# Step 0 of a top-p graph layer: candidate rule, place of two search points, and order of normalisation changed

## The diff under test

Four things change, all in step 0 or ahead of it.

- The second search point is worked out by ScalarE behind the Sign pass of the first, as step 1 does it, and the third by VectorE at the start of its choice; GpSimd keeps only the column sums and starts them earlier.
- The six passes stand behind copies 0 to 5 and no longer behind 0, 1, 2, 3, 5 and 6.
- The rule that takes the upper end itself as the cut compares the missing mass with 0.8 of the candidates times the guessed point, and no longer with 0.6 of them times the upper end.
- ScalarE normalises part g + 1 in group g, and VectorE puts off the low parts of the groups by one part.

```diff
-NEAR = 0.6
+NEAR = (0.8, 0.6)
-PASS_AT = ((0, 1, 2, 3, 5, 6), (0, 1, 2, 3, 4, 5, 6, 7))
+PASS_AT = ((0, 1, 2, 3, 4, 5), (0, 1, 2, 3, 4, 5, 6, 7))
...
-            def newton(u, b, e):
...
-            pool.wait_ge(q_done, NGROUP)
+            pool.wait_ge(wq_full, 1)
+            pool.wait_ge(affine_ready, PARTS)
             add_columns(0, range(NPIECE))
...
+            for u in range(1, T):
+                add_columns(u, range(NPIECE))
...
             for g in range(NGROUP):
-                if g % 2 == 0 and g // 2 + 1 < PARTS:
-                    normalise(g // 2 + 1)
+                if g + 1 < PARTS:
+                    normalise(g + 1)
...
+                    q.mark(act.activation(next1, root, ACT.Identity, scale=-2 * P_NUC / DENSITY, bias=point0))
...
-                    if s == 0 and e and k % 2 == 0:
-                        act.wait_ge(point_set, t + 1)
...
-                    if s and k % 2 and e < 2:
+                    if k % 2 and e < POINTS[s] - 1:
                         log_next = (next1, next2)[e]
                         point = points[:, b, e + 1:e + 2]
+                        aim = 2 + e if s else 5
                         act.wait_ge(passes_done, done + 1)
-                        q(act.activation(left, signs[:, b, e:e + 1], ACT.Identity, scale=0.5, bias=fixed[:, 2 + e:3 + e]))
+                        q(act.activation(left, signs[:, b, e:e + 1], ACT.Identity, scale=0.5, bias=fixed[:, aim:aim + 1]))
                         q(act.activation(gain, left, ACT.Identity, scale=points[:, b, e:e + 1], bias=relus[:, b, e:e + 1]))
-                        if e == 0:
+                        if e == 0 and s:
                             q.mark(act.activation(next2, gain, ACT.Identity, scale=rate, bias=next2))
                         q(act.activation(left, gain, ACT.Identity, scale=rate, bias=log_next))
                         q(act.activation(left, left, ACT.Relu, scale=-1.0, bias=fixed[:, 4:5]))
...
-                if k:
-                    for g in range((k - 1) * NGROUP // PARTS, k * NGROUP // PARTS):
-                        group_low(0, g)
-            for g in range((PARTS - 1) * NGROUP // PARTS, NGROUP):
+                if k >= 2:
+                    group_low(0, k - 2)
+            for g in range(PARTS - 2, NGROUP):
                 group_low(0, g)
...
+                def newton(b, q):
+                    near, excess, grow = points[:, b, 1:2], at_points[:, 0, 1:2], points[:, b, 2:3]
+                    q(v.scalar_tensor_tensor(out=way, in0=near, scalar=AIMS[0][1], in1=excess, op0=ALU.mult, op1=ALU.add))
+                    q(v.tensor_scalar(way, way, rates[:, b:b + 1], 1.0, ALU.mult, ALU.add))
+                    q(v.tensor_scalar(way, way, 0.0, 2.0, ALU.max, ALU.min))
+                    q(v.scalar_tensor_tensor(out=way, in0=way, scalar=0.5, in1=way, op0=ALU.mult, op1=ALU.mult))
+                    q(v.tensor_scalar(way, way, 0.5, near, ALU.add, ALU.mult))
+                    q.mark(v.tensor_scalar(grow, way, BELOW_1, None, ALU.min))
...
-                    v.tensor_scalar(new[:, 0:1], hi[:, 0:1], 0.9995, point, ALU.mult, ALU.min)
-                    q(v.scalar_tensor_tensor(out=spare, in0=hi[:, 0:1], scalar=NEAR * 8 * ROUNDS_OF_8[s], in1=hi[:, 1:2],
+                    q(v.tensor_scalar(new[:, 0:1], hi[:, 0:1], 0.9995, point, ALU.mult, ALU.min))
+                    least_left = hi[:, 0:1] if s else new[:, 0:1]
+                    q(v.scalar_tensor_tensor(out=spare, in0=least_left, scalar=NEAR[s] * 8 * ROUNDS_OF_8[s], in1=hi[:, 1:2],
                                              op0=ALU.mult, op1=ALU.add))
...
-                    if s == 0:
-                        dve.wait_ge(search_done, t + 1)
-                    else:
-                        dve.wait_ge(passes_done, passed(t, 1) + PASSES[1])
+                    dve.wait_ge(passes_done, passed(t, s) + PASSES[s])
```

More of the change, by code:

```diff
@@ L185, in build @@
         guess = sb("guess", [P, 14])
-        step = sb("step", [P, 6])
-        fixed = sb("fixed", [P, 5])
+        fixed = sb("fixed", [P, 6])
         ends = sb("ends", [P, 4, 4])
@@ L227, in build @@
         passes_done = sem("passes_done")
-        point_set = sem("point_set")
-        search_done = sem("search_done")
         masked = sem("masked")
@@ L420, in add_columns @@
                     seq.renew()
-            def newton(u, b, e):
[L424 to L433, removed]
-                if e == 0:
-                    seq.mark(pool.tensor_scalar(points[:, b, 1:2], grow, points[:, b, 0:1], BELOW_1, ALU.mult, ALU.min))
-                    pool.tensor_scalar(minus[:, 1:2], grow, minus[:, 0:1], -BELOW_1, ALU.mult, ALU.max).then_inc(point_set, 1)
-                else:
-                    pool.tensor_scalar(points[:, b, 2:3], grow, points[:, b, 1:2], BELOW_1, ALU.mult, ALU.min).then_inc(search_done, 1)
-                seq.renew()
@@ L441, in tile0 @@
[L441 to L449, removed]
-            pool.wait_ge(q_done, NGROUP)
-            add_columns(0, range(NPIECE))
@@ L634, in search_pass @@
                     q(act.activation(lead, root, ACT.Identity, scale=-QUANTILE, bias=log_z))
-                    if s:
-                        q.mark(act.activation(point0, spread, ACT.Identity, scale=2.0, bias=lead))
+                    q.mark(act.activation(point0, spread, ACT.Identity, scale=2.0, bias=lead))
                     q(act.activation(points[:, b, 0:1], spread, ACT.Exp, scale=2.0, bias=lead))
                     q.mark(act.activation(minus[:, 0:1], points[:, b, 0:1], ACT.Copy, scale=-1.0))
+                    q.mark(act.activation(next1, root, ACT.Identity, scale=-2 * P_NUC / DENSITY, bias=point0))
                     if s:
-                        q.mark(act.activation(next1, root, ACT.Identity, scale=-2 * P_NUC / DENSITY, bias=point0))
                         q.mark(act.activation(next2, root, ACT.Identity, scale=-4 * P_NUC / DENSITY, bias=point0))
@@ L957, in _ @@
             v.memset(fixed[:, 4:5], 1 - TOP)
+            v.memset(fixed[:, 5:6], AIMS[0][0] + N / 2)
             seq(v.memset(pad[:, :], 0.0))
@@ L1134, in find_cut @@
                     signed_sums(b, q)
+                    if s == 0:
+                        newton(b, q)
                     upper_end(b, q)
```

## The program it belongs to

```python
h = relu(layernorm(x))                       # 4096 x 256
S = adj + I                                  # 4096 x 4096
Rf, Rb = S / rowsum(S), S / colsum(S)[:, None]
Xf, Xb, Xa = h, h, h
for s in range(2):
    logits = (Xa @ W1) @ W2 @ (Xa @ W3).T    # 4096 x 4096
    # of every row keep the largest entries until their softmax reaches 0.9
    A = softmax(where(kept, logits, -inf))
    Xf, Xb, Xa = Rf @ Xf, Rb @ Xb, A @ Xa
    Z = Z + Xf @ U1[s] + Xb @ U2[s] + Xa @ U3[s]
out = x + layernorm(h + Z) * gamma + beta
```

## The kernel as it stood

| what | value |
|---|---|
| median of 3 executions | 3219.94 us (3219.05 to 3221.55) |
| the profiled execution's own time | 3220.73 us |
| its span in the trace | 3218.9 us |
| busy share of the span | PE 93%, DVE 80%, ACT 74%, POOL 42% |
| PE busy in the 40 us from 580 (step 0) | 37.88 us at a granted clock of 1.00 |
| PE busy in the 40 us from 460 | 0.00 us at a granted clock of 0.50 |
| PE busy in the 40 us from 500 | 16.88 us at a granted clock of 0.66 |
| PE busy in the 900 us from 1700 (step 1) | 895.49 us at a granted clock of 1.00 |

### One profiled run, no edit

How to read it: one execution, slowest core, us unless ns; L and a number is a source line. 1 busy time by engine, 2 the same in 40 slices (tenths; PEclk the granted TensorE clock), 3 DMA queues, 4 the chain that set the end, 5 groups by cost and what they waited for, 6 DMA issues and landing times.

```text
span 3218.9 us, 40854 instructions
## 1 busy us (share of the span) xinstructions
PE 2982.8 (93%) x12036; PEld 2080.2 (65%) x12036; DVE 2580.1 (80%) x7750; ACT 2382.0 (74%) x2920; POOL 1338.4 (42%) x2143
## 2 busy tenths in 40 slices
PE   5799954999999999889999999999999999999997
PEld 3688843887788877654446666666666666666665
DVE  3577788777777777635629999999999999999995
ACT  4777743777777777738548888888888888888881
POOL 0676671777667766403521222322322322323223
PEclk8999987999999999999999999999999999999999
DMA  4221110121211121020011111111111111111110
GB/s 148 78 70 62 60 39 28 57 63 58 63 60 57 58 65 57 14 73 18 24 54 48 57 52 57 57 50 57 57 50 58 53 52 60 50 57 56 50 56 27
DMA packets 126024, 177.81 MB, mean 55 GB/s; under 512 B 13232, under 2 KB 60144, under 8 KB 125680
## 3 DMA queue, kind: packets, MB, share of 16 engines
q1 hardware_dynamic: 124896, 173.98, 17.2%
q10 hardware_dynamic: 784, 0.23, 0.0%
HBM read 157.38 MB, written 16.78 MB: 54 GB/s over the span
## 4 chain that ended last, share of the span: by engine, by line
DVE 42%; ACT 18%; issue 17%; PE 14%; POOL 7%; DMA 0%; DVEq 0%; ACTq 0%; POOLq 0%; SPq 0%
ACT dump L648 10%; DVE scratch L1223 6%; DVE scratch L1183 5%; DVE shared L1188 4%; DVE scratch L1142 4%; PE acc L843 4%; POOL minus L436 4%; ACT probs L625 4%; DVE probs L1025 3%; PE sx L820 3%; PE sx L894 2%; PE acc L894 2%; DVE shared L1197 2%; DVE shared L1195 2%; ACT xt L670 1%
## 5 line engine op out<-in xcount | busy, mean ns | idle before, releaser
L648 ACT ACTIVATE dump<-probs,minus 128x4096 int8<-128x4096 f32 x320 | 1184.7, 3702 | 201.7 <-POOL minus L436 201.2
L843 PE MATMUL acc<-nodes,xt 128*128 128x256 f32 x4096 | 986.7, 383 | 71.5 <-ACT xt L670 67.3
L843 PEld LDWEIGHTS acc<-nodes,xt 128*128 128x128 f32 x4096 | 770.0, 191 | 299.1 <-ACT xt L670 104.3
L820 PE MATMUL sx<-big,adj_ring 128*128 128x512 f32 x2048 | 917.5, 594 | 9.4 <-DVE parts L1044 8.2
L820 PEld LDWEIGHTS sx<-big,adj_ring 128*128 128x128 f32 x2048 | 372.0, 190 | 401.3 <-issue 387.1
L670 ACT ACTIVATE xt<-tr 128x512 f32<-128x512 f32 x512 | 297.7, 591 | 358.9 <-PE tr L832 334.8
L820 PE MATMUL sx<-nodes,adj_ring 128*128 128x257 f32 x2048 | 486.6, 383 | 16.9 <-DMA adj_ring<-adj_t_dram 16.3
L820 PEld LDWEIGHTS sx<-nodes,adj_ring 128*128 128x128 f32 x2048 | 374.5, 191 | 67.8 <-DMA adj_ring<-adj_t_dram 15.2
L832 PE MATMUL tr<-ident,probs 128*128 128x128 f32 x2048 | 308.8, 274 | 79.1 <-DVE small L1334 79.0
L414 POOL TENSOR_TENSOR parts<-adj_ring 128x256 f32<-128x256 f32 x256 | 310.6, 1213 | 167.3 <-DVE probs L1000 76.7
L1025 DVE TENSOR_SCALAR_CACHE_REDUCE probs<-logits 128x1024 f32<-128x1024 f32 x256 | 305.1, 1221 | 56.9 <-PE logits L807 55.1
(11 more groups left out here) (284 smaller groups left out, 3746.4 us busy)
## 6 DMA issues: line engine op xcount, KB each, us to landing
adj_ring<-adj_t_dram SPq DMA_DIRECT2D x512, 256.0 KB, 2.7
q_dram<-probs SPq DMA_DIRECT2D x32, 256.0 KB, 2.5
q_tile<-q_dram SPq DMA_DIRECT2D x64, 128.0 KB, 2.7
nodes<-x_in_dram SPq DMA_DIRECT2D x4, 1024.0 KB, 10.6
base_dram<-parts SPq DMA_DIRECT2D x32, 128.0 KB, 1.7
parts<-base_dram SPq DMA_DIRECT2D x32, 128.0 KB, 2.2
x_in<-x_in_dram SPq DMA_DIRECT2D x32, 128.0 KB, 2.0
out_dram<-x_in SPq DMA_DIRECT2D x32, 128.0 KB, 2.9
```

Source lines behind the costliest of these rows:

```text
L648: act.activation(dump[:, :], probs[:, b, :], func, bias=minus[:, e:e + 1], accum_out=into[:, b, e:e + 1]).then_inc(passes_done, 1)
L820: ins = nc.tensor.matmul(sx[:, 0:width], adj_ring[:, k % RING, c, :], src[:, ch, 0:width], start=ch == 0, stop=ch == T - 1)
L843: ins = nc.tensor.matmul(acc[:, 0:D], xt[:, k % 2, j * P:(j + 1) * P], nodes[:, ch, 0:D], start=ch == 0, stop=ch == T - 1)
```

## Timing with the edit

Faster: a run takes 3.6% less time than it did.

The changed kernel takes 3102.88 us (median of 4, 3101.67 to 3104.05) against 3220.18 us of the kernel before (3219.05 to 3221.55). The ratio is 0.9636, with a 95% interval of 0.9619 to 0.9652, so it is faster by 117 us.

The account below looks back on a forecast made before the run. TensorE, busy 37.88 of 40 us, was taken as the bound on step 0's tiles. 3220 - 22 (tiles) - 11 (start) - 75 (branch) = 3112 us, range 3088 to 3195; 3187 if the branch stays.

Parts of the forecast that it names:

- a branch that resolves a tile with further passes: Step 0, a tile resolved at 445 us: about 75 us in all, given 0.6 to go with the change.
- A tie: At the threshold in the resolved tile of step 0: nothing in the change cures it, and the time is 3187 us.
- The gain of 0.8 us a tile: Step 0 tiles: what late copies, 1.2 us together, leave of the at most 2 us; 22 us over 28 tiles.
- TensorE's two stalls: Step 0 tiles: copies 2 and 4, behind added small ScalarE operations, and a pass between copies 4 and 5; 1.2 us late.
- TensorE stalled before the last batch: Step 0 tiles: 1.74 us idle since the last batch's copy stands behind a late pass; the change ends it.
- ScalarE's wait of 6.68 us for GpSimd: Step 0 tiles, before the second point: ScalarE idles 6.68 us but isn't the limit, so not 6.7 us can be won.
- at most 2 us a tile can be won: Step 0 tiles: TensorE is busy 37.88 of 40 us, so only some 2 us of a tile are idle.
- The start: Ahead of step 0: two statistics waits go and the first tile's search loses its trip to GpSimd; 11 us in all.
- two waits of 4.29 us: Ahead of step 0: waits for the statistics that go with the change, counted within the 11 us.
- The strongest counter case: Step 0, other tiles: the looser rule lets nine entries into one segment; old branch plus another of 75 us, 3262 us.

## Afterwards

### Why the prediction was right, and where it was wrong

The measured gain of 117 us against the forecast 108 hides terms that came out right for another reason, and in part by luck.

The main cause of the outcome was forecast: a branch that resolves a tile with further passes was taken once before and isn't any more. Forecast at 75 us, it measured 71.8 us as the excess of one interval between tiles (109.73 against 37.89 us). The prediction left open whether the rule, the points or neither would cure it. The rule does: with it alone the store of the masked tile ran 32 times and not 33, and the full change with the old rule ran 33 stores and took 3170.1 us. A tie, which the prediction gave as the way in which the branch stays, is excluded by that. Which half of the rule cures it, the factor 0.8 or the guessed point, is not shown.

The gain of 0.8 us a tile, 22 us in all, came out at 0.79 us and 22.2 us, with TensorE's two stalls of 0.52 and 0.81 us where they were placed. The reason given for it was wrong. The prediction held that TensorE stalled before the last batch since that copy stands behind a late pass, and that moving the passes ends it. With the passes put back and all else changed the stall stayed away, and a tile took 36.81 us, less than the 37.10 of the full change. The stall was the tail of ScalarE's wait for the second point: in a kernel in which only that wait was shortened, passes and points as before, TensorE waited for a copy once in 350 us, for 0.4 us. That 0.8 us a tile came out is luck. Against tiles of 37.89 us before, and of 35.37 us where that wait is short and nothing was moved, the full change's 37.10 us are 2.52 us won and 1.73 us lost again.

The step that failed behind it is that ScalarE's wait of 6.68 us for GpSimd was held to cost nothing, and was read as the price of doing the Newton step there. Some 4.3 us of it were one operation on 128 x 1 that takes 0.29 us alone and took 4.55 us, because it began together with VectorE's 4.48 us store of the masked tile. Written one operation earlier, with nothing else changed, it took 0.30 us; the wait fell to 2.2 us, the tile from 37.89 to 35.37 us, and the kernel from 3218.2 to 3150.0 us. The row for it stands in the chain of the kernel before (start us, us, what), beside neighbours of 0.2 to 0.4 us, and the prediction passed over it:

```profile
929.15 0.30 POOL points L435
929.45 4.54 POOL minus L436
```

The page "SBUF — State Buffer" of the Trainium skill, section "Who interferes with whom", says that a VectorE instruction with two inputs in SBUF contends with a GpSimd instruction that reads SBUF. The trace agrees: the store takes both inputs from SBUF, and the held operation ends 0.07 us behind it.

So "at most 2 us a tile can be won" was wrong too: 2.5 us were to be had. The estimate took TensorE's modelled busy time as its floor, 37.88 of 40 us. That is 35.8 us in a tile of 37.9, while the same matmuls are 35.24 us busy in a tile of 35.37. The floor was half a microsecond too high, and in the shorter tile TensorE has next to nothing left to gain.

Hence the move of the points is worth something only against the kernel before. With the old rule the full change is 48.2 us faster than the kernel before, of which the new order of normalisation makes 13.0; the remaining 35 us are won by the move together with the new places of the passes, 22 us by the shorter tile and the rest in the first and last tiles. With the new rule the clash was gone already: the rule and the new order of normalisation without move and places took 3069.5 us, 33 us less than the full change. There move and places are a net cost: 46.2 us over the tiles, less 11.9 us at the two ends of step 0. The places are the small part, 0.29 us of the 1.73 us a tile. The rest comes with the move, and 1.33 us a tile stand in the trace as TensorE's two stalls behind the small ScalarE operations, six of which hold a copy back by 2.3 us.

The start was forecast at 11 us and gave 20.5 by the fourth tile. 13.8 us of it are there by the first tile. They are the order of normalisation, where only two waits of 4.29 us had been counted; that part alone measured 13.0 us. The other 6.7 us came with the move of the points, since without it the fourth tile began 7.3 us later; how much of that is ScalarE's shorter wait and how much GpSimd's earlier column sums wasn't separated. The last tiles gave 4.4 us that weren't counted, and step 1 became longer by 2.2 us. That goes with the new rule: in the four kernels that have it, step 1 takes 1815.1 to 1816.0 us, and in the four with the old one 1811.3 to 1813.4. The rule's edit gives VectorE one more wait in step 1 as well; that this is the cause is argued, not shown.

The strongest counter case, more rows sent to the branch by the looser rule, didn't occur: no kernel with the rule took it.

Why the rule alone ended the clash in most tiles is shown in part. The new rule makes VectorE wait once more before its comparison, and from the start of its choice to the store it takes 22.76 us in place of 22.16. So the store starts 0.36 us or more behind the small operation in nearly every ordinary tile, where it started together with it before. The extra wait wasn't tried by itself. In that kernel one later tile fell back to 37.91 us, with ScalarE's wait at 6.69 us again; there the choice took 22.32 us and the store met the small operation once more. So its good phase isn't a safe one.

### What to carry to other kernels

Before moving work off an engine because another waits for it, compare each operation in that wait with its neighbours: one that takes 15 times its usual duration is being held by something, and an exchange of two lines gained 68 us here, where moving the whole computation, with the new places of the passes, gained 35. Test the parts of a change alone and together; a part that pays against the old kernel can cost 33 us once another part has ended the wait that it cured. A pipelined engine's modelled busy share is no exact floor: the same matmuls fitted in 35.4 us, where 95% of a 37.9 us tile had been read as the least.

### What the runs showed of the hardware that was not expected

- A GpSimd operation on 128 x 1 takes 0.29 us, and 4.55 us when it starts together with a VectorE operation of two 128 x 4096 f32 inputs (4.48 us). With the rule alone the small operation and the column sum behind it (0.73 us) were past or running when the store started; the column sum after them, 0.46 us at other times, then took 4.52 us.
- The clash holds its phase. In the kernel before the median of the 32 instances was 4.557 us; with the rule and the new order of normalisation together the median was 0.291 us and the highest 4.570 us. In these two kernels and in that with the rule alone the small operation was held where the store started within 0.02 us of it, and not where the store started 0.12 us or more behind. So a tenth of a microsecond separates two rhythms, 37.9 and 35.4 us a tile. Why the two starts fall together so exactly is not shown.
- VectorE pays a little as well: where its store started during a column sum of GpSimd on 128 x 256, it took 4.69 to 4.98 us and not 4.48.
